# A fused attention and FFN layer: the fp16 halves of q and k made ahead of the transposes, on another engine

**Profiler page.** The page is one execution under the profiler, slowest core; times in us unless marked ns, Lnnn a source line. Parts: engine busy times, 40 slices in busy tenths (PEclk is TensorE's granted clock), DMA queues, the critical chain, the costliest instruction groups (busy, mean ns, idle before and its releaser), DMA issues.

```text
span 865.5 us, 19887 instructions
## 1 busy us (share of the span) xinstructions
PE 737.1 (85%) x7341; PEld 469.4 (54%) x7366; DVE 727.8 (84%) x2189; ACT 521.5 (60%) x1054; POOL 244.0 (28%) x246
## 2 busy tenths in 40 slices
PE   2755888878988887898888789988798999999998
PEld 2522544434554543464544345544356888888887
DVE  7798889999998999998899999899953777766675
ACT  2621687888668787866888886798994112121111
POOL 4510354545345444533445444000000000000000
PEclk9955899999999999999999999999999999999999
DMA  6143001022230102323011221400011101111100
GB/s 208 57 145 90 5 2 50 26 63 87 69 105 2 50 27 63 88 71 103 3 41 35 63 87 52 123 2 4 2 51 49 49 25 37 37 50 49 50 25 24
DMA packets 53627, 46.94 MB, mean 54 GB/s; under 512 B 7734, under 2 KB 47257, under 8 KB 53532
## 3 DMA queue, kind: packets, MB, share of 16 engines
q1 hardware_dynamic: 51532, 43.37, 16.9%
q10 hardware_dynamic: 2000, 2.31, 0.8%
HBM read 28.61 MB, written 16.78 MB: 52 GB/s over the span
## 4 chain that ended last, share of the span: by engine, by line
PE 38%; DVE 38%; ACT 14%; DMA 4%; issue 3%; SPq 1%; ACTq 1%; POOL 0%; DVEq 0%; POOLq 0%
DVE maxj L865 11%; ACT probs L750 10%; DVE mfull L869 9%; PE sc L1297 8%; PE ov L1383 5%; PE mx L1438 5%; PE mx L1165 5%; DVE picked L1086 4%; PE sc L1217 3%; PE mx L1190 3%; PE mx L1297 3%; DMA xin<-in_L_attn_x_dram 2%; DVE xnT L998 2%; PE sc L1212 2%; DVE hhi L999 1%
## 5 line engine op out<-in xcount | busy, mean ns | idle before, releaser
L750 ACT ACTIVATE probs<-sc,escale 128x512 f32<-128x512 f32 (+1 forms) x640 | 379.0, 649 | 67.8 <-PE sc L1217 57.1
L615 POOL TENSOR_TENSOR wlook<-wlook,picked 128x484 f32<-128x484 f32 x144 | 178.0, 1243 | 251.9 <-DVE picked L1086 251.4
L865 DVE CUSTOM_DVE_ANT_0 maxj<-mx,causal 128x128 bf16<-128x128 f32 (+3 forms) x512 | 219.6, 488 | 10.1 <-PE mx L1190 8.2
L869 DVE TENSOR_REDUCE mfull<-mx 128x1 f32<-128x512 f32 x256 | 163.0, 684 | 19.3 <-PE mx L1190 19.1
L1383 PE MATMUL ov<-probs,vaug 128*32 128x256 f32 (+1 forms) x2560 | 159.0, 366 | 0.0
L1190 PE MATMUL mx<-ks,qs 48*128 48x512 f16 (+3 forms) x768 | 116.4, 340 | 48.1 <-DVE mfull L869 20.3
L1217 PE MATMUL sc<-qs,ks 50*128 50x256 f16 (+1 forms) x1280 | 118.5, 263 | 27.7 <-ACT probs L750 27.0
L1383 PEld LDWEIGHTS ov<-probs,vaug 128*32 128x32 f32 x2560 | 67.0, 109 | 68.4 <-issue 40.4
L561 POOL TENSOR_TENSOR rstd<-var,minus_half 128x4 f32<-128x4 f32 (+1 forms) x12 | 15.4, 1284 | 291.4 <-DVE var L805 291.4
L704 ACT ACTIVATE probs<-sc 128x512 f32<-128x512 f32 x40 | 23.9, 598 | 119.4 <-PE sc L1297 85.1
L1217 PEld LDWEIGHTS sc<-qs,ks 50*128 50x128 f16 x1280 | 47.2, 95 | 83.2 <-ACT probs L750 66.5
(11 more groups left out here) (147 smaller groups left out, 1255.1 us busy)
## 6 DMA issues: line engine op xcount, KB each, us to landing
parts_scratch<-parts SPq DMA_DIRECT2D x16, 512.0 KB, 3.2
qs<-parts_scratch SPq DMA_DIRECT2D x90, 64.0 KB, 2.2
ks<-parts_scratch SPq DMA_DIRECT2D x90, 64.0 KB, 2.2
xres<-in_L_attn_x_dram SPq DMA_DIRECT2D x32, 128.0 KB, 2.2
x_scratch<-x2t SPq DMA_DIRECT2D x32, 128.0 KB, 1.7
xin<-x_scratch SPq DMA_DIRECT2D x8, 512.0 KB, 4.1
out_dram<-x2t SPq DMA_DIRECT2D x32, 128.0 KB, 1.8
xin<-in_L_attn_x_dram SPq DMA_DIRECT2D x3, 1024.0 KB, 6.8
```

Of the source, the lines that this page charges most:

```text
L615: nc.gpsimd.tensor_tensor(w, w, picked[:, step % 2, 0:LW], ALU.add).then_inc(picked_free, 1)
L750: nc.scalar.activation(probs[:, u % NPROBS, par * HP:(par + 1) * HP, 0:w], sc_bank(u, par)[:, :, 0:w], ACT.Exp, scale=escale[:, 0:1]).then ...
L865: last = nc.vector.tensor_tensor_reduce(out=maxj[:, k, col:col + w], in0=src, in1=causal[:, BANK - w:], scale=1.0, scalar=LEAST, op0=ALU.a ...
L869: last = nc.vector.reduce_max(mfull[:, at], src, AX_X)
```

**Starting point.**

| | before |
|---|---|
| median of 3 runs | 868.15 us (867.03 to 874.22) |
| profiled execution, its own time | 867.36 us |
| its span | 865.5 us |
| PE busy | 737.1 us (85%) |
| VectorE (DVE) busy | 727.8 us (84%) |
| ScalarE (ACT) busy | 521.5 us (60%) |
| GpSimd (POOL) busy | 244.0 us (28%) |
| chain that ended last | PE 38%, DVE 38%, ACT 14%, DMA 4% |

**Task.**

```python
qkv = x @ w_qkv + b_qkv
q, k, v = jnp.split(qkv, 3, axis=-1)
q = _rmsnorm(q, q_ln_w)
k = _rmsnorm(k, k_ln_w)
q = q.reshape(B, S, H, hd).transpose(0, 2, 1, 3)   # k and v alike
scores = jnp.einsum('bhqd,bhkd->bhqk', q, k) * scale
scores = jnp.where(causal[None, None], scores, min_val)
probs = jax.nn.softmax(scores, axis=-1)
out = jnp.einsum('bhqk,bhkd->bhqd', probs, v)
x = x + out.transpose(0, 2, 1, 3).reshape(B, S, D) @ w_out + b_out
# FFN: _ghost_linear with w = lut[idx], silu(gate) * up, down
```

**Modification.** In the passes, not in the prologue, GpSimd cuts each normalized tile in SBUF: it copies `qkn` to fp16 and subtracts that copy for the rest. PE transposes both halves in fp16 (8 transposes of 128x128 in place of 4 in f32; they fill the same bank), and VectorE copies the bank to `parts` in one operation. The cast that ScalarE made goes away, and so does the subtraction of VectorE. Three waits are new: GpSimd waits for `qkn` and for the buffer's last copy, PE for the cut, and VectorE, before it overwrites `qkn`, for the cut of two tiles earlier.

```diff
+            qkcut = sba("qkcut", [P, 2, 2, 2 * D], F16)
@@ GpSimd
+            def cut_qk(t):
+                pool.wait_ge(qkn_ready, n(qkn_ready))
+                if n.count(qkcut_out) or t >= 2:
+                    pool.wait_ge(qkcut_out, n(qkcut_out))
+                nc.gpsimd.tensor_copy(qkcut[:, t % 2, 0, :], qkn[:, t % 2, :]).then_inc(pool_self, 1)
+                pool.wait_ge(pool_self, n(pool_self))
+                nc.gpsimd.tensor_tensor(qkcut[:, t % 2, 1, :], qkn[:, t % 2, :], qkcut[:, t % 2, 0, :],
+                                        ALU.subtract).then_inc(qkcut_ready, 1)
@@ GpSimd, in each period, ahead of the additions to wlook
+                        elif job[0] == "R":
+                            cuts.append(job[1])
...
+                    for t in cuts:
+                        cut_qk(t)
@@ ScalarE, in the passes
-                    elif kind == "T":
-                        t_part(job[1])
@@ VectorE
+            def cut_part(t):
+                dve.wait_ge(misc_dve, n(misc_dve))
+                k, m = banks.of("T", t)
+                nc.vector.tensor_copy(parts[:, :, :, t * P:(t + 1) * P], m.bitcast(F16).rearrange("p (i a r) -> p i a r", i=2, a=4)
+                                      ).then_inc(bank_free[k], 1)
+                signal(qkcut_out)
+                if t % 2 == 1:
+                    signal(parts_ready)
@@ VectorE, in the passes
-                        t_part(job[1])
+                        cut_part(job[1])
...
                         if job[0] == "R":
+                            if n.count(qkcut_ready) or job[1] >= 2:
+                                dve.wait_ge(qkcut_ready, n(qkcut_ready))
                             qk_norm(job[1])
@@ PE
+            def transpose_cut(t):
+                m = take("T", t).bitcast(F16)
+                pe.wait_ge(qkcut_ready, n(qkcut_ready))
+                for i in range(2):
+                    for a in range(4):
+                        at = (4 * i + a) * P
+                        last = nc.tensor.transpose(m[:, at:at + P], qkcut[:, t % 2, i, a * P:(a + 1) * P], identh[:, :])
+                last.then_inc(misc_dve, 1)
@@ PE, in the passes
-                        transpose_qk(job[1])
+                        transpose_cut(job[1])
```

More of the change, by code:

```diff
@@ L345, in layer_kernel @@
         stack_ready = [sem(f"stack_ready{g}") for g in range(NG)]
+        qkcut_ready, qkcut_out = sem("qkcut_ready"), sem("qkcut_out")
         stack_free, stack_early = sem("stack_free"), sem("stack_early")
@@ L569, in roots_of_qk @@
                                         ALU.pow).then_inc(rs_ready, 1)
+            def cut_qk(t):
[6 more added lines that the diff above has]
+                                        ALU.subtract).then_inc(qkcut_ready, 1)
+            n(qkn_ready, RT)
             pool.sem_inc(pool_self, -3)
@@ L603, in body @@
                 for p in range(NP):
+                    cuts = []
                     for job in jobs[p]:
```

**Forecast.** The prediction took VectorE's cost per tile to bound the kernel in the tile stretches. Its terms, 3 + 2 - 1 + 2.5 - 2.4, gave about 4 us gained, near 864 us, with a range of 856 to 877.

**Outcome.** Change in run time: +1.2%.

| | before | after |
|---|---|---|
| median | 867.94 us (4 runs, 867.03 to 874.22) | 878.91 us (4 runs, 876.80 to 883.23) |
| ratio | | 1.0115, 95% interval 1.0079 to 1.0151 |
| profiled execution, its own time | 867.36 us | 880.08 us |
| its span | 865.5 us | 878.3 us |
| mean granted clock of TensorE | 0.970 | 0.957 |

The account below looks back on a forecast made before the run.

Parts of the forecast that it names:

- The setting: In the tile stretches of the first three passes VectorE, busy 17.3 to 19.2 us of every 20, sets the pace; ScalarE has spare time.
- TensorE's eight fp16 transposes: On PE, per tile, the eight fp16 transposes were claimed to cost about what four in f32 did.
- The cost of the new copy: VectorE's copy of 1024 fp16 elements, about 0.6 us, was to cost 0.09 us less than the old operation, 2 us in all.
- The signal that follows it: A signal of some 0.04 us after VectorE's new copy was to take back 1 us in all.
- The gains: Claimed savings in the tile stretches: 3 us of waits, 2 us from the copy, 2.5 us from banks, less 1 us signal.
- collisions: GpSimd working while VectorE does was to cost VectorE 0.1 us per tile, 2.4 us in all.
- the wait for ScalarE's cast: VectorE no longer waits for ScalarE's cast: 1.0 us in a pass, 3 us in three.
- earlier banks: Banks freed one operation earlier, and ScalarE's relief letting some scores start sooner, were put at 2 to 3 us.
- the other side: VectorE blocked half a microsecond per tile, or copy at twice the time: 12 us, 878 us; slower by over 1%: chance 0.22.

**Why the prediction was wrong.**

The kernel was predicted at 864 us, with a range of 856 to 877, and measured 878.91. The main cause of the loss is that GpSimd's cut pushed its operations on into VectorE's normalizations and table lookups, and VectorE stood still in those until GpSimd's operation was over. In the trace after, these two kinds of operation took 10.9 us more than before (x normalizations 562 ns in place of 410, lookups 509 in place of 468). The stretches in which the tiles are made took 5.4 us longer than before, and another 5.6 us came behind them, where TensorE's granted clock had fallen. With the fp16 transposes and the single copy kept but the cut left out, the kernel took 869.18 us, a ratio of 0.9993 to before. With the cut alone added to the old kernel it took 884.40 us, a ratio of 1.0173.

- **The setting held.** VectorE sets the pace in the stretches where q and k of the next batch are made. ScalarE's 9 us less of work bought nothing that shows; it waited longer for TensorE instead (70.0 us for the main scores in place of 57.1). TensorE's eight fp16 transposes cost about what the four in f32 did, as predicted (0.61 us in place of 0.66 per tile).
- **The cost of the new copy was mis-sized a little.** It was estimated at 0.6 us from a copy of 128 elements and took 681 ns; the subtraction that it replaced took 689. The 2 us that the sum counted for it were not there. The signal that follows it was put at 0.04 us per tile, 1 us in all. VectorE leaves 0.04 us between two operations of which the second waits for the first, but here the next operation overlaps the recorded end of the copy by 0.06 to 0.08 us, where it overlapped the subtraction by 0.08, so the signal cost some 0.01 us.
- **The gains were mis-sized.** The prediction added up to 6.5 us ahead of collisions (the wait for ScalarE's cast, the copy, earlier banks, less the signal). With the cut left out, the stretches that enclose the 24 tiles took 205.07 us in place of 206.44, a gain of 1.4 us. VectorE's waits for the cast did vanish (8.9 us before, 5.8 after, the rest in the prologue), but of these 3.1 us only 1.9 came off VectorE's idle time in the stretches (14.6 to 12.7 us), and it was busy 0.6 us longer. What the earlier freeing of the banks gave was not separated.
- **The term that failed is the collisions.** They were put at 0.1 us per tile, 2.4 us. They were 0.45 us of VectorE per tile, 10.9 us, of which 6.75 us became time in the stretches, against the version without the cut. The prediction had the mechanism, from one normalization of 826 ns against a median of 348, and named 0.5 us per tile as the way in which the time would end on the other side, at 878 us. Its own terms do not give that number: 868.2 less 6.5 of gains plus 12 of collisions is 874. That 878 lies so near the measured time is luck, as gains that did not come and the clock made up the difference. What the prediction did not do is lay the two engines' lists side by side. The new work took 0.78 and 1.17 us per tile ahead of an addition of 1.2 us, a spell that ends 3.3 us after the normalization of q and k. One or two of VectorE's lookups follow that normalization at once, and its next lookup or normalization of x comes 2.3 to 3.6 us after it. That GpSimd was busy only 28% of the time says nothing on this. The other side was measured too: with the same amount of GpSimd work one period later, behind the addition and read by nobody, the kernel took 872.02 us, a ratio of 1.0032. Its stretches were 2.8 us longer than without the cut, which is what three collisions of 0.94 us with another, small VectorE operation come to.
- **It is the moment and not the amount.** With only the cast of the cut, two fifths of the work, there was no loss against the kernel before (868.88 us, a ratio of 0.9997). With the additions moved ahead of the cut, the subtraction hit the normalizations instead, 882.60 us.
- **The clock was not in the sum at all.** Directly, the stalls cost 5.4 us in the stretches of the tiles (206.44 to 211.82). Behind them TensorE ran partly at its lower level, with a granted clock of 0.66 to 0.71 in stretches of 10 us that had 1.00 before, and the same instructions took 5.6 us more. Over 46 executions of the kernel before, the time rises by an estimated 5.4 us for each 0.01 that the mean clock is lower. The four executions after have a mean clock of 0.9585 and lie 5.8 us above that line, which fits the 5.4 us counted directly.
- **What brings the clock down.** The versions with stalls that cost time or long waits of TensorE had mean clocks of 0.944 to 0.959 over their executions, those without 0.963 to 0.967, with either form of transpose; single executions of the two groups overlap (the kernel before alone spans 0.957 to 0.971). In their profiled executions TensorE had no matmul under way for 30.8 to 40.2 us of the stretches in the first group, and for 25.1 to 28.5 in the second. That the stalls lower the clock is so shown in the mean. Where it falls in a given execution is not: the first pass had the same stalls and kept its clock, and the version with the cut work a period later had one fall as well (26.3 us from period 22 to 30 of its first pass, at 0.87).
- **With the measured terms the sum comes out.** 867.9, less 1.4 of gains, plus 6.75 of collisions, plus 5.6 for the clock, is 878.9 us. This is an estimate, as the last term is from one profiled execution.

The Trainium skill, page "SBUF — State Buffer", section "Who interferes with whom", states that a VectorE operation in a two-port mode and a GpSimd operation exclude each other for the length of the whole instruction, and that the one issued first wins. The traces agree with it for GpSimd's wide operations (484 and 512 columns): lookups, normalizations and the scaling of the maxima, all single-source operations within SBUF, ended 0.03 to 0.27 us after the GpSimd operation in whose course they began. That they ran in a two-port mode no run shows. In one thing the measurement differs, and it decides: GpSimd's roots of 2 columns (0.7 to 0.9 us) blocked nothing: in the trace before, 28 normalizations and lookups began with more than 0.45 us of a root left and took their usual 404 to 473 ns. Which of two was issued first the recorded times do not settle when they are this close: with the additions ahead of the cut, seven operations were held up although they are recorded as beginning less than 0.02 us before the subtraction. The section also states that a reduction never contends; the maxima from PSUM kept their mean of 682 ns (684 before).

The page "TensorE: Matmul & The Clock Gate" of the Trainium skill states in its Part 1 that a monitor of the array's activity sets its clock to half or full rate. This agrees with mean clocks that were lower (0.944 to 0.959) in those versions where TensorE stood idle longer (30.8 to 40.2 us of the stretches).

What stays open: two versions that split the cut over two periods had no long normalizations and were still slow. In one (895.26 us) TensorE waited 24.1 us for the late half. In the other (891.69 us) the transposes came a period later, its waits for the reload of k rose from 7.0 to 13.3 us, and the causes of its loss were not separated. So a version with all the work done and no collisions and no new waits was not found.

**What to carry to other kernels.**

Before moving work to GpSimd, mark on VectorE's timeline the single-source operations that read and write SBUF, and see whether GpSimd's new spell of wide operations, with everything queued behind it, ends before the next of them; idle share is no measure of this. Price a stall by what is left of it after the wait that would have followed: here 10.9 us of stalls took 6.75 us of time. An operation that became long without being changed, and ends just behind one of another engine, is the sign to look for. And where the engine that sets the pace stalls, read TensorE's granted clock in the stretches behind it too: here its fall doubled the direct loss.

**What the runs showed of the hardware.**

- The length of a VectorE operation can depend on what GpSimd was doing as it began: a scaling of 32 columns, 0.18 us in the median, took 1.12 us as a GpSimd subtraction of 1.16 us had begun 0.08 us earlier.
- It depends on the GpSimd operation too: additions, casts and subtractions of 484 or 512 columns held VectorE up, the roots of 2 columns did not, though they take 0.7 to 0.9 us (a normalization begun 0.04 us into a root of 0.86 us took 0.41 us).
- VectorE's copy of 1024 fp16 elements from PSUM to SBUF took 681 ns, the same time as an f32 subtraction of 512 elements from PSUM (689 ns). From 128 elements (206 ns) to 1024 the slope is 0.53 ns per element (475 ns over 896), not the 0.4 that the prediction drew from operations of another kind.
- GpSimd's cast of 512 f32 elements to fp16 took 783 ns when it began during a lookup of VectorE and 610 ns when it did not: the hindrance works both ways.
